# Second attention's pads, exponentials and expert tiles in another order, a root of seven steps, two expert tiles in score banks

## The chip, the cores and the metric

The kernel runs on one core of one Trainium2 chip. The metric is device time in microseconds (us), the median over several executions. The engines are TensorE (PE in the profile, PEld its weight loads), VectorE (DVE), ScalarE (ACT), GpSimd (POOL) and SyncE (SP), which here only issues DMAs.

## The reference

The input is 32 sequences of 256 tokens by 128 features. Each goes through two residual layers, and no sequence needs another one:

```
x = x + _layernorm(_L0_attn_ref(_layernorm(x), ...))   # first layer
x = x + _layernorm(_L0_ffn_ref(_layernorm(x), ...))    # second layer

# _L0_attn_ref: 16 heads of 64
q, k, v = x @ Wq, x @ Wk, x @ Wv
k, v = short_conv(k, kconv_w), short_conv(v, vconv_w)      # 4 taps over the tokens, then silu
q, k = group_rmsnorm(q, qnw, H), group_rmsnorm(k, knw, H)
cum = jnp.cumsum(log_sigmoid(x @ Wf + bf), axis=1)
scores = einsum(q, k) * scale + (cum[.., :, None] - cum[.., None, :])   # causal
out = softmax(scores) @ v
out = out / rms(out) * onw * silu(x @ Wg);  return out @ Wo

# _L0_ffn_ref: 16 heads of 8, then four experts
h = _rms(x, n1_w);  q, k = _rms(heads(wq), qn_w), _rms(heads(wk), kn_w);  v = heads(wv)
x = x + masked(softmax(causal(q @ k * HD ** -0.5)) @ v @ wo.T)
xf = _rms(x, n2_w);  wts = top-2 of softmax(xf @ gate_w.T), made to sum to 1
o0 = gelu(xf @ e0_up.T) @ e0_down.T
o1 = silu(xf @ e1_w1.T) * (xf @ e1_w2.T) @ e1_down.T
o2 = gelu(gelu(gelu(xf @ e2_l1.T) @ e2_l2.T) @ e2_l3.T) @ e2_l4.T
o3 = gelu(gelu(xf @ e3_down.T) @ e3_up.T) @ e3_out.T
return x + masked(sum of wts[:, i] * oi)
```

## The kernel before

**Blocks and stages.** A block is one sequence. It passes through four stages: X (layernorm of x, its transpose xT, the decay gates, the projections of v), A (first attention), B (second layer's norms, attention and routing) and E (experts, mix, last layernorm, store). The program is 35 segments, written out in full; a segment works on four blocks at once, X two blocks ahead of B, A one ahead, E one behind. So 31 segments have both attentions and 32 have the second one. Most products are made in fp16 with a high and a low part of each operand, three matmuls for one; "split" and "low part" (`split_hT`, `gelu_lo`, `swiglu_lo`, `split_cum`, `split_turned`) are VectorE's instructions that make the second piece.

**Order.** Nothing schedules at run time. Each engine has one list, written by hand, and takes it in order in each segment:

```
        def run(engine, *stages):
            for seg in segments:
                for block, stage in stages:
                    if block in seg.offset:
                        stage(seg)
```

An engine that waits on a semaphore therefore holds everything behind it in its list. `Signal` counts the semaphores: `seg.of(signal, n)` is the count for the block that this stage works on, `seg.at("A", signal, n)` that of stage A's block.

**Banks.** TensorE's results lie in PSUM: two work banks (ring `WORK`), two more that also take values (ring `SPARE`, pv in the profile) and two pairs of score banks (`pair_ring`: each pair of heads of either attention takes the next one). A ring lists the names in the order in which they take its banks; TensorE's `take` waits until the former user has been read (`work_freed`). `pair_ring.place` gives a pair's bank and the count of the semaphores `probs_ready` (exponentials written) and `probs_used` (values multiplied).

**Names.** In the lists, q00 to q11, k00 to k11 and g00 to g11 are halves of the first attention's projections (L1425). `tanh_kg`/`silu_kg` is the activation behind k and g (ACT L737, DVE L1080), `project_q` the copy of q (ACT L725). e2a, e2b, e2c are the three layers of expert 2, e3a and e3b those of expert 3, e0, e1a and e1b the first ones of experts 0 and 1 (PE L1651; `gelu` on ACT reads each bank twice, L878 and L879; `gelu_lo` L1308).

**Head.** `first_norm` (L1198) and `layernorm_b` (L1191) make z and h of block B, `turn_h` transposes h into hT, `split_hT` (L1204) and `qkv_b` (L1558) follow. `square_b` and `norm_b` (POOL) and `root_b` (DVE) normalize q and k of the second attention. `root` is an inverse square root on VectorE, a seed by bit shift and three Newton rounds of three instructions (L992 to L997). `pads` (L1223 to L1231) lays the heads out with gaps (k_pad, q_pad), TensorE transposes them (`turn_pads` L1571, banks kpT and qpT), and ScalarE's `copy_pads` brings them to kTb and qTb: the first quarter of each (L843 and four copies at L848), then the other three (L849 and four at L853). Pairs 0 and 1 need the first quarter, pairs 2 and 3 the next one.

**Second and third stage.** `attend_b(p)` on TensorE is scores of pair p (`scores_b` L1582 to L1587) and values of pair p - 1 (`values_b` L1605); on ScalarE it is `exps` (L780 for this attention, L777 for the first). ScalarE's table of functions has to be changed from GELU to exp ahead of them (`fetch_exp` L834) and back (L838). In between, `k_unit` and `q_unit` on TensorE transpose the first attention's k and q (kT0 to kT3, qT0 to qT3); ScalarE copies the high part (L760, L766), VectorE makes the low one (L1120, L1124), and DMAs stack them as the first attention wants them: SyncE issues those of k (`stack_k`), POOL those of q (`stack_q` L669 to L677, six for each of four units). `norm_qk` (POOL L617) normalizes q and k by `root_qk`. `stats_x` (DVE L977) and `rstd_a` (POOL L590 and L592) belong to the layernorm of the block that comes in. SyncE's list has `move_cum` (DMAs of cum's parts), the load of x and `stack_k` behind each other.

**Last stage.** A0 to A7 are the pairs of the first attention (`scores_a` L1485 to L1487). Behind them on VectorE come ao and the mix of the experts, the gates and yT; the last things in its list are `split_cum` (L1060 to L1068), `route_weights` (13 instructions, L1274 to L1302), `stats_of_o` (L977), `layernorm_o`, `stats_of_b` and `layernorm_b`.

## Time and profile before

| | us |
|---|---|
| median of 3 runs | 3385.25 (3384.72 to 3387.58) |
| the profiled execution | 3386.3 |
| its span, first to last instruction | 3384.5 |
| one full segment in it (1590.64 to 1690.65) | 100.01 |

The mean granted clock of TensorE over the span is 0.943 of full speed. The page has 59679 instructions: TensorE 21376 matmuls, VectorE 6242, ScalarE 3264, GpSimd 1664. Of its chain that ended last it names no line with a whole per cent of the span, so the time is read segment by segment. The segment that starts at 1590.64 is cut into four stretches: the head (to the last GELU read), the second stage (pads, first exponentials, to the values of pair 2), the third (the rest of the second attention beside the transposes of k and q) and the last, which begins with A0's first scores. A window row gives busy time and, in brackets, instructions of each engine, then the granted clock, the share of the DMA engines and their GB/s. In a timeline row the times are start and duration, and the bracket is the engine's idle time before it and the engine, tile and line that ended it. Busy times of neighbours overlap, since instructions are pipelined.

### The profile page before, as it was taken

The page shows a single profiled execution, that of the slowest core. Times are in us where ns is not written, and L with a number is a line of the kernel's source. Part 1 is how long each engine was busy: PE and PEld are TensorE (multiplying, and loading weights), DVE is VectorE, ACT ScalarE, POOL GpSimd, SP SyncE. Part 2 cuts the span into 40 slices and gives each one's busy share as a digit, 9 for nine tenths or more (in the row PEclk, how much of TensorE's full clock was granted, in tenths as well). Part 3 has the DMA queues.
Part 4 walks back from the last instruction along what each step waited for, and adds up shares of the span by engine and source line. Part 5 has one row for each costly group of instructions (what it writes and reads, how often), then busy time and mean ns, then how long its engine had stood idle before and what let it go on. Part 6 is the DMA issues. An engine that isn't in the chain of part 4 may idle for free. (4 is left out here: it accounts for less than half of the span.)

```text
span 3384.5 us, 59679 instructions
## 1 busy us (share of the span) xinstructions
PE 2732.6 (81%) x21376; PEld 1748.6 (52%) x21376; DVE 2332.9 (69%) x6242; ACT 1780.4 (53%) x3264; POOL 1365.5 (40%) x1664
## 2 busy tenths in 40 slices
PE   0788888888888888888888888888888888888875
PEld 0455555555555555555555555555555555545553
DVE  5557766767776667776767776666777666777664
ACT  0345555565555555554555555555555556555553
POOL 2344334444334444433444433444433444433441
PEclk9899999999999999999999999999999999999987
DMA  3111011111011111001111101111101111101110
GB/s 107 42 42 42 8 43 44 40 44 42 15 36 44 40 44 44 25 23 44 40 44 44 35 14 44 42 42 44 42 9 42 44 40 44 42 15 35 43 40 4
DMA packets 125116, 128.42 MB, mean 38 GB/s; under 512 B 30484, under 2 KB 111768, under 8 KB 124568
## 3 DMA queue, kind: packets, MB, share of 16 engines
q1 hardware_dynamic: 100248, 74.22, 7.9%
q0 software_dynamic: 24576, 50.38, 5.6%
q8 instruction: 174, 2.85, 0.3%
q14 instruction: 118, 0.97, 0.1%
HBM read 18.85 MB, written 4.98 MB: 7 GB/s over the span
## 5 line engine op out<-in xcount | busy, mean ns | idle before, releaser
L617 POOL TENSOR_TENSOR arena<-arena,root_qk 128x1024 f32<-128x1024 f32 x128 | 279.6, 2214 | 215.1 <-DVE root_qk L997 215.1
L1605 PE MATMUL pv<-probs,vb 128*32 128x256 f32 (+1 forms) x2048 | 256.6, 379 | 123.8 <-ACT probs L780 123.7
L777 ACT ACTIVATE probs<-scores 128x768 f32<-128x768 f32 x256 | 207.5, 810 | 212.3 <-PE scores L1487 209.7
L1425 PE MATMUL work<-w_k,xh 128*128 128x512 f16 x1024 | 304.9, 379 | 6.8 <-ACT vb L828 6.7
L1493 PE MATMUL pv<-probs,vs 128*65 128x256 f32 x1024 | 307.5, 382 | 0.3
L602 POOL TENSOR_TENSOR o_sb<-arena 128x512 f32<-128x512 f32 x128 | 159.0, 1242 | 284.8 <-DVE arena L1080 284.8
L737 ACT ACTIVATE tanh_a<-work 128x512 f32<-128x512 f32 x256 | 152.8, 597 | 230.2 <-PE work L1425 225.1
L789 ACT ACTIVATE tanh_b<-pv 65x512 f32<-65x512 f32 x256 | 151.6, 592 | 222.6 <-PE pv L1494 222.6
L628 POOL TENSOR_TENSOR arena<-o_sb 128x512 f32<-128x512 f32 (+1 forms) x96 | 127.0, 1323 | 295.0 <-DVE o_sb L1134 295.0
L1605 PEld LDWEIGHTS pv<-probs,vb 128*32 128x32 f32 x2048 | 110.6, 121 | 256.9 <-issue 218.4
L780 ACT ACTIVATE probs<-scores 128x768 f32<-128x768 f32 x256 | 207.7, 812 | 64.1 <-PE scores L1587 63.0
L1485 PE MATMUL scores<-arena 128*128 128x256 f16 (+1 forms) x1024 | 238.4, 246 | 0.0
L1462 PE MATMUL work<-ident,arena 128*128 128x128 f32 x1280 | 201.9, 292 | 34.5 <-DVE o_sb L1124 11.9
L1486 PE MATMUL scores<-q,k 70*128 70x256 f16 (+3 forms) x1024 | 227.5, 247 | 0.0
L1080 DVE SCALAR_TENSOR_TENSOR arena<-tanh_a,work 128x512 f32<-128x512 f32 x256 | 172.3, 683 | 67.7 <-ACT tanh_a L737 67.4
L1308 DVE TENSOR_TENSOR hid<-arena,hid 128x512 f16<-128x512 f32 x160 | 177.5, 1125 | 55.6 <-ACT hid L879 55.6
L1124 DVE SCALAR_TENSOR_TENSOR o_sb<-work,w_col,o_sb 128x256 f16<-128x256 f32 x256 | 112.0, 479 | 140.2 <-ACT o_sb L766 140.2
L1120 DVE TENSOR_TENSOR arena<-work,arena 128x512 f16<-128x512 f32 x192 | 129.0, 685 | 106.5 <-ACT arena L760 106.5
L1487 PE MATMUL scores<-mask,identb 128*128 128x128 bf16 x1024 | 199.9, 220 | 0.0
L1494 PE MATMUL pv<-probs,vs 128*65 128x128 f32 x1024 | 195.5, 273 | 0.0
L1425 PE MATMUL work<-w_k,xl 128*128 128x512 f16 x512 | 194.1, 379 | 0.0
L1462 PEld LDWEIGHTS work<-ident,arena 128*128 128x128 f32 x1280 | 145.9, 147 | 92.3 <-issue 65.1
(320 smaller groups left out, 7480.2 us busy)
## 6 DMA issues: line engine op xcount, KB each, us to landing
arena<-arena SPq DMA_DIRECT2D x512, 64.0 KB, 2.6
arena<-o_sb POOLq DMA_DIRECT2D x512, 64.0 KB, 2.4
k<-arena SPq DMA_DIRECT2D x256, 64.0 KB, 2.6
q<-o_sb POOLq DMA_DIRECT2D x256, 64.0 KB, 2.4
x_load<-in_L_attn_x SPq DMA_DIRECT2D x32, 128.0 KB, 2.1
x_keep<-in_L_attn_x SPq DMA_DIRECT2D x32, 128.0 KB, 2.1
out<-x_keep SPq DMA_DIRECT2D x32, 128.0 KB, 1.8
arena<-in_L_attn_kconv_w SPq DMA_DIRECT2D x1, 2048.0 KB
```

The lines of the kernel that those rows point to most:

```text
L617: pool.tensor_tensor(heads, heads, r, ALU.mult).then_inc(done.sem, 1)
L777: act.activation(probs[slot][:], src, ACT.Exp).then_inc(probs_ready[slot], 1)
L780: act.activation(probs[slot][:].rearrange("p i t -> p (i t)"), src, ACT.Exp)\
L1308: dve.tensor_tensor(dst[:, 1].rearrange("p c t -> p (c t)"), src[:, 0:cols], dst[:, 0].rearrange("p c t -> p (c t)"), ALU.subtract).then_i ...
L1425: last = pe.matmul(out_ap, lhs(a, j), rhs(b, j), start=start and n == 0, stop=n == total - 1)
L1462: last = pe.transpose(bank[:, i * T + t * P:i * T + (t + 1) * P], src[:, t, c * P:(c + 1) * P], ident[:])
L1485: pe.matmul(dst, k1[:, i, p, keys], q1[:, i, p, toks], start=True, stop=False)
L1486: pe.matmul(dst, k2[rows[i], i, p, keys], q2[rows[i], i, p, toks], start=False, stop=False)
L1487: last = pe.matmul(score_banks[slot][:, i, cols.start:cols.start + P], identb[:], mask[:], start=False, stop=True)
L1493: pe.matmul(dst, v(0), pr[:, i, 0:T], start=True, stop=False)
L1494: return pe.matmul(dst[:, P:T], v(1), pr[:, i, T:T + P], start=False, stop=True)
L1605: last = pe.matmul(dst, vb[:, s, head, :], flat[:, s * 2 * T + i * width:s * 2 * T + (i + 1) * width], start=s == 0, stop=s == 1)
```

## The change

Nothing of the mathematics is changed but the root: two rounds of three instructions with other constants, of which the second is a cubic one with four instructions, so a seed and seven steps where it had a seed and nine.

The tiles e3b and e2c go to the two pairs of score banks, the first bank of each, ahead of pair 0 and pair 1 (ring `SCORES`), and qkv0 and qkv1 from work to spare banks. The rest is order:

- TensorE: k01 comes ahead of e2a, k10 is cut by taps around `turn_h` and `qkv_b`, q01 and e3a come behind `qkv_b`, and the pads are transposed between e3b and e2c.
- ScalarE: `copy_pads` becomes three functions, its instructions unchanged. The first quarters come ahead of e2c's GELU, the others behind the exponentials of pair 1, and `hi_e1` behind them.
- VectorE: `layernorm_b` (h) moves from the end of a segment to behind the first silu of the next one, `first_norm` (z) and `split_cum` to behind `root_qk`, `route_weights` to ahead of `outputs_b` (there as stage E), `stats_x` from behind kT0 to behind qT1, the pads ahead of the low part of e0, and the low parts of e3b, e2c and e1 between those of kT and qT.
- POOL: the weights of q are multiplied in ahead of `norm_b`, which comes ahead of `square_k(1, 0)`; the pads no longer wait for that product.

Code lines move with it: what is L1651, L1571, L1582 to L1587 and L1605 before (experts, pads, scores, values) is L1683, L1603, L1614 to L1619 and L1637 after; L780 is L788 and L1308 is L1324.

What follows is the order of the instructions in one full segment. On TensorE, the place is between the experts' first layers and the second attention; scores0 and scores1 are the two pairs of score banks, work0 and work1 the work banks. Before:

```order
L1651 MATMUL work0<-h3a,e3_upT 128x256 x6
L1651 MATMUL work1<-hid1,e2_l3T 128x256 x12
L1571 MATMUL work0<-ident16,k_pad 128x128 x8
L1571 MATMUL work1<-ident16,q_pad 128x128 x8
L1582 MATMUL scores0<-qTb,kTb 128x512
L1583 MATMUL scores0<-mask,identb 128x2x128
L1585 MATMUL scores0<-qTb,kTb 128x256
L1587 MATMUL scores0<-mask,identb 128x256
L1582 MATMUL scores1<-qTb,kTb 128x512
```

After:

```order
L1683 MATMUL scores0<-h3a,e3_upT 128x256 x6
L1603 MATMUL work0<-ident16,k_pad 128x128 x8
L1603 MATMUL work1<-ident16,q_pad 128x128 x8
L1683 MATMUL scores1<-hid1,e2_l3T 128x256 x12
L1614 MATMUL scores0<-qTb,kTb 128x512
L1615 MATMUL scores0<-mask,identb 128x2x128
L1617 MATMUL scores0<-qTb,kTb 128x256
L1619 MATMUL scores0<-mask,identb 128x256
L1614 MATMUL scores1<-qTb,kTb 128x512
```

The transposes of the pads stand one place earlier, between the two expert tiles, and these have gone from the work banks to the score banks that pairs 0 and 1 take next.

On ScalarE, the same place; L878 and L879 (L894 and L895 after) are the two reads of a GELU tile. Before:

```order
L878 ACTIVATE arena<-work0 128x512
L879 ACTIVATE hid2<-work0 128x512
L878 ACTIVATE arena<-work1 128x512
L879 ACTIVATE hid0<-work1 128x512
L834 ACT_TABLE_LOAD
L834 ACTIVATE exp_mark<-n1w_col 128x1
L843 ACTIVATE kTb<-work0 128x256
L848 ACTIVATE qTb<-work1 32x256 x4
L849 ACTIVATE kTb<-work0 128x768
L853 ACTIVATE qTb<-work1 32x3x256 x4
L780 ACTIVATE probs0<-scores0 128x768
L890 ACTIVATE hid01<-tanh_b 128x512
```

After:

```order
L894 ACTIVATE arena<-scores0 128x512
L895 ACTIVATE hid2<-scores0 128x512
L854 ACTIVATE kTb<-work0 128x256
L860 ACTIVATE qTb<-work1 32x256 x4
L894 ACTIVATE arena<-scores1 128x512
L895 ACTIVATE hid0<-scores1 128x512
L842 ACT_TABLE_LOAD
L842 ACTIVATE exp_mark<-n1w_col 128x1
L788 ACTIVATE probs0<-scores0 128x768
L788 ACTIVATE probs1<-scores1 128x768
L864 ACTIVATE kTb<-work0 128x768
L869 ACTIVATE qTb<-work1 32x3x256 x4
```

The first quarters have moved from behind the table load to ahead of e2c's reads, and the other quarters from ahead of the exponentials of pair 0 to behind those of pair 1.

On VectorE, the low parts between the expert tiles and the turned k and q (L1308, after L1324, is an expert's low part, L1120 and L1124, after L1137 and L1141, those of kT and qT, BN_STATS on x_load is `stats_x`). Before:

```order
L1308 TENSOR_TENSOR hid2<-arena,hid2 128x512
L1308 TENSOR_TENSOR hid0<-arena,hid0 128x512
L1308 TENSOR_TENSOR hid01<-tanh_b,hid01 128x512
L1120 TENSOR_TENSOR arena<-work0,arena 128x512
L977 BN_STATS stats_a<-x_load 128x6 x2
L980 MEMSET mark 128x1
L982 BN_AGGR mv_a<-stats_a 128x2 x2
L1124 SCALAR_TENSOR_TENSOR o_sb<-work1,w_col,o_sb 128x256 x2
L1120 TENSOR_TENSOR arena<-work0,arena 128x512
L1124 SCALAR_TENSOR_TENSOR o_sb<-work1,w_col,o_sb 128x256 x2
```

After:

```order
L1215 TENSOR_SCALAR flow_b<-x1,mv_b,b1 128x128 x2
L1137 TENSOR_TENSOR arena<-work0,arena 128x512
L1141 SCALAR_TENSOR_TENSOR o_sb<-work1,w_col,o_sb 128x256 x2
L1324 TENSOR_TENSOR hid2<-arena,hid2 128x512
L1137 TENSOR_TENSOR arena<-work0,arena 128x512
L1141 SCALAR_TENSOR_TENSOR o_sb<-work1,w_col,o_sb 128x256 x2
L993 BN_STATS stats_a<-x_load 128x6 x2
L996 MEMSET mark 128x1
L998 BN_AGGR mv_a<-stats_a 128x2 x2
L1324 TENSOR_TENSOR hid0<-arena,hid0 128x512
L1137 TENSOR_TENSOR arena<-work0,arena 128x512
L1324 TENSOR_TENSOR hid01<-tanh_b,hid01 128x512
```

The three low parts of the experts have gone in between the turned tiles, z (L1215) stands ahead of kT0, and the statistics of x come behind qT1 instead of kT0.

The diff, cut to its core:

```diff
...
-ROOT_ROUNDS = 3
+CUBIC = 3.0 / 8.0
+ROOT_STEPS = 8
...
+SCORES = [("E", "e3b"), ("E", "e2c")] + ATTENTION
...
+            def weight_q(seg):
+                pool.wait_ge(qk_squared.sem, seg.of(qk_squared, 1))
...
+            def norm_b(seg):
...
-            run(pool, square_k(0, 0), square_k(0, 1), ("B", square_b), square_k(1, 0), ("B", norm_b), square_k(1, 1),
+            run(pool, square_k(0, 0), square_k(0, 1), ("B", square_b), ("B", weight_q), ("B", norm_b), square_k(1, 0), square_k(1, 1),
...
+            def copy_first_k(seg):
...
+            def copy_first_q(seg):
...
+            def copy_other_pads(seg):
...
-            run(act, project_q("q00"), tanh_kg_of("k00"), gelu_of("e2a", h2a), tanh_kg_of("k01"), ("B", copy_hT),
-                project_q("q01"), gelu_of("e3a", h3a), copy_qkv(0), copy_qkv(1), tanh_kg_of("k10"), project_q("q10"),
+            run(act, project_q("q00"), tanh_kg_of("k00"), tanh_kg_of("k01"), gelu_of("e2a", h2a), ("B", copy_hT),
+                copy_qkv(0), copy_qkv(1), tanh_kg_of("k10"), project_q("q01"), gelu_of("e3a", h3a), project_q("q10"),
                 gelu_of("e0", h0), tanh_kg_of("k11"), project_q("q11"), gelu_of("e2b", h2b), ("E", tanh_e1),
-                gelu_of("e3b", h3b), gelu_of("e2c", h2c), ("B", fetch_exp), ("B", copy_pads),
-                attend_b(0), ("E", hi_e1), attend_b(1, 2), turn("kT", k_turned, 0), attend_b(3), turn("qT", q_turned, 0), attend_b(4),
+                gelu_of("e3b", h3b), ("B", copy_first_k), ("B", copy_first_q), gelu_of("e2c", h2c), ("B", fetch_exp),
+                attend_b(0, 1), ("B", copy_other_pads), ("E", hi_e1), attend_b(2), turn("kT", k_turned, 0), attend_b(3), turn("qT", q_turned, 0), attend_b(4),
...
-                for r in range(ROOT_ROUNDS):
-                    k, last = n + 3 * r, r == ROOT_ROUNDS - 1
-                    link(dve.tensor_tensor(a, y, y, ALU.mult), k + 2)
-                    link(dve.scalar_tensor_tensor(out=a, in0=a, scalar=-0.5, in1=v, op0=ALU.mult, op1=ALU.mult), k + 3)
-                    link(dve.scalar_tensor_tensor(out=dst if last else y, in0=a, scalar=1.5, in1=y, op0=ALU.add,
-                                                  op1=ALU.mult), k + 4, not last)
+                link(dve.tensor_tensor(a, y, y, ALU.mult), n + 2)
+                link(dve.scalar_tensor_tensor(out=a, in0=a, scalar=-0.5 * CUBIC, in1=v, op0=ALU.mult, op1=ALU.mult), n + 3)
+                link(dve.scalar_tensor_tensor(out=y, in0=a, scalar=1.5 * CUBIC, in1=y, op0=ALU.add, op1=ALU.mult), n + 4)
+                link(dve.tensor_tensor(a, y, y, ALU.mult), n + 5)
+                link(dve.scalar_tensor_tensor(out=a, in0=a, scalar=CUBIC ** -2, in1=v, op0=ALU.mult, op1=ALU.mult), n + 6)
+                link(dve.scalar_tensor_tensor(out=dst, in0=a, scalar=-10.0 / 3.0, in1=a, op0=ALU.add, op1=ALU.mult), n + 7)
+                link(dve.scalar_tensor_tensor(out=dst, in0=dst, scalar=5.0, in1=y, op0=ALU.add, op1=ALU.mult), n + 8, False)
...
-                dve.wait_ge(q_weighted.sem, seg.of(q_weighted, 1))
...
-            run(dve, silu_kg("k00"), ("B", first_norm), gelu_lo("e2a", h2a), ("B", split_hT), silu_kg("k01"),
-                gelu_lo("e3a", h3a), ("A", lambda s: sum_qk(s, 0, "q")), ("A", lambda s: sum_qk(s, 0, "k")),
-                ("B", root_b), silu_kg("k10"), gelu_lo("e0", h0), silu_kg("k11"), gelu_lo("e2b", h2b), ("B", pads),
-                ("A", lambda s: sum_qk(s, 1, "q")), ("A", lambda s: sum_qk(s, 1, "k")), ("A", root_qk),
-                ("E", swiglu), gelu_lo("e3b", h3b), gelu_lo("e2c", h2c), ("E", swiglu_lo), turn("kT", k_turned, 0), ("X", stats_x), turn("qT", q_turned, 0),
-                turn("kT", k_turned, 1), turn("qT", q_turned, 1), turn("kT", k_turned, 2), turn("qT", q_turned, 2),
-                ("X", layernorm_x), turn("kT", k_turned, 3), turn("qT", q_turned, 3), ("B", outputs_b), ("E", lambda s: mix(s, (0, 1, 2, 3))), copy(0),
+            run(dve, silu_kg("k00"), ("B", layernorm_b), silu_kg("k01"), ("B", split_hT), gelu_lo("e2a", h2a),
+                ("A", lambda s: sum_qk(s, 0, "k")), ("B", root_b), silu_kg("k10"), gelu_lo("e3a", h3a), ("B", pads),
+                gelu_lo("e0", h0), silu_kg("k11"), gelu_lo("e2b", h2b), ("A", lambda s: sum_qk(s, 0, "q")),
+                ("E", swiglu), ("A", lambda s: sum_qk(s, 1, "k")), ("A", lambda s: sum_qk(s, 1, "q")), ("A", root_qk),
+                ("A", split_cum), ("B", first_norm), turn("kT", k_turned, 0), turn("qT", q_turned, 0),
+                gelu_lo("e3b", h3b), turn("kT", k_turned, 1), turn("qT", q_turned, 1), ("X", stats_x),
+                gelu_lo("e2c", h2c), turn("kT", k_turned, 2), ("E", swiglu_lo), turn("qT", q_turned, 2),
+                ("X", layernorm_x), turn("kT", k_turned, 3), turn("qT", q_turned, 3), ("E", route_weights),
+                ("B", outputs_b), ("E", lambda s: mix(s, (0, 1, 2, 3))), copy(0),
...
-                ("X", split_cum), ("B", route_weights), ("A", stats_of_o), ("A", layernorm_o), ("A", stats_of_b),
-                ("A", layernorm_b))
+                ("A", stats_of_o), ("A", layernorm_o), ("A", stats_of_b))
...
+            def project_taps(seg, name, first, end):
+
+                m, t, lo = name[0], int(name[1]), int(name[2]) * HALF
+                if first == 0:
+                    bank, full = take(seg, name)
+                else:
+                    bank, slot, _ = work_of(seg, name)
+                    full = work_filled[slot]
+                last = three(bank[:], x_cols(t, 0), lambda b, j: proj[m][:, b, j, lo:lo + HALF], list(range(first, end)),
+                             first == 0, end == TAPS)
+                if end == TAPS:
+                    last.then_inc(full, 1)
...
-            run(pe, project_a("q00", "k00"), on_x("e2a", l1), project_a("k01"), ("B", turn_h), project_a("q01"),
-                on_x("e3a", e3d, P), qkv_b(0), qkv_b(1), project_a("k10", "q10"), on_x("e0", up0),
-                project_a("k11", "q11"), deeper("e2b", l2, "e2a", h2a), on_x("e1a", up1), on_x("e1b", up2),
-                deeper("e3b", e3u, "e3a", h3a), deeper("e2c", l3, "e2b", h2b), ("B", turn_pads),
+            def taps_of(name, first, end):
+                return "A", lambda s: project_taps(s, name, first, end)
+
+            run(pe, project_a("q00", "k00", "k01"), on_x("e2a", l1), taps_of("k10", 0, 1), ("B", turn_h),
+                taps_of("k10", 1, 3), qkv_b(0), qkv_b(1), taps_of("k10", 3, 4), project_a("q01"), on_x("e3a", e3d, P),
+                project_a("q10"), on_x("e0", up0), project_a("k11", "q11"), deeper("e2b", l2, "e2a", h2a),
+                on_x("e1a", up1), on_x("e1b", up2), deeper("e3b", e3u, "e3a", h3a), ("B", turn_pads),
+                deeper("e2c", l3, "e2b", h2b),
...
```

`project_taps` makes one projection in pieces of its four taps in the same bank. Other lines of the diff only follow the moves: the two other lists of rings, waits that count by the stage they now stand in, and the count of a root's semaphore.

## Rows read from the trace of the kernel before

**Rows 1.** The page, part 1: busy time, share of the span, instructions of each engine.

```profile
PE 2732.6 (81%) x21376; PEld 1748.6 (52%) x21376; DVE 2332.9 (69%) x6242; ACT 1780.4 (53%) x3264; POOL 1365.5 (40%) x1664
```

**Rows 2.** Windows, one full segment in four stretches: stretch, length, busy times, clock, DMA.

```profile
1590.64:1615.00 24.36, 21.39 (x130) 11.77 (x128) 18.69 (x57) 13.28 (x28) 9.67 (x10) 1.00 0.05 14
1615.00:1629.30 14.30, 7.56 (x53) 3.86 (x52) 12.15 (x22) 11.39 (x19) 8.72 (x4) 0.76 0.01 1
1629.30:1642.26 12.96, 11.84 (x102) 7.57 (x101) 7.46 (x20) 9.73 (x19) 10.67 (x22) 1.00 0.66 172
1642.26:1690.65 48.39, 42.68 (x393) 30.41 (x391) 33.16 (x97) 21.14 (x37) 12.92 (x17) 1.00 0.09 24
```

**Rows 3.** Waits of TensorE: total us, times, longest us.

```profile
PE pv L1605 <- ACT probs L780: 123.7, 32, 4.2
```

**Rows 4.** Timeline of TensorE in the head.

```profile
1590.63 0.59 PE L1425 MATMUL pv<-w_q,xh 128*128 128x512 f16 x2
...
1594.62 0.83 PE L1651 MATMUL pv<-xfT,e_l1T 128*128 128x256 f16 x6 [0.58 <-DVE x L1170]
...
1600.69 0.50 PE L1651 MATMUL pv<-xfT,e_downT 128*128 128x256 f16 x3 [1.68 <-DVE hT L1204]
...
1612.18 0.83 PE L1651 MATMUL pv<-xfT,e_w2T 128*128 128x256 f16 x6 [0.48 <-ACT hid L879]
```

**Rows 5.** Timeline of TensorE in the second stage.

```profile
1616.24 0.61 PE L1571 MATMUL work<-ident,q_pad 128*128 128x128 f16 x8 [0.70 <-ACT hid L879]
1618.64 0.38 PE L1582 MATMUL scores<-qTb,kTb 128*128 128x512 f16 x1 [1.79 <-ACT kTb L843]
...
1624.31 1.49 PE L1605 MATMUL pv<-probs,vb 128*32 128x256 f32 x8 [4.20 <-ACT probs L780]
...
1629.30 0.84 PE L1605 MATMUL pv<-probs,vb 128*32 128x256 f32 x8
```

**Rows 6.** Timeline of ScalarE in the second stage.

```profile
1615.02 0.60 ACT L878 ACTIVATE arena<-work 128x512 f32<-128x512 f32 x1 [0.23 <-PE work L1651]
1615.51 0.59 ACT L879 ACTIVATE hid<-work 128x512 f16<-128x512 f32 x1
1616.12 1.28 ACT L834 ACT_TABLE_LOAD   x1
...
1617.79 1.55 ACT L848 ACTIVATE qTb<-work 32x256 f16<-32x256 f16 x4
1619.36 0.81 ACT L849 ACTIVATE kTb<-work 128x768 f16<-128x768 f16 x1
1620.07 3.26 ACT L853 ACTIVATE qTb<-work 32x768 f16<-32x768 f16 x4
1623.36 0.81 ACT L780 ACTIVATE probs<-scores 128x768 f32<-128x768 f32 x1
```

**Rows 7.** Timeline of VectorE at the segment's end.

```profile
1587.73 0.27 DVE L1060 CAST c_parts<-xn 16x256 f16<-16x256 f32 x1
...
1591.91 0.49 DVE L977 BATCH_NORM_STATS2 stats_o<-pv 128x6 f32<-128x128 f32 x2
```

**Rows 8.** Third stage: timelines of VectorE and POOL; DMA issues, page, part 6.

```profile
1630.17 0.48 DVE L977 BATCH_NORM_STATS2 stats_a<-x_load 128x6 f32<-128x128 f32 x2
...
1635.52 0.88 DVE L1124 SCALAR_TENSOR_TENSOR o_sb<-work,w_col,o_sb 128x256 f16<-128x256 f32 x2 [1.46 <-ACT o_sb L766]
...
1631.93 0.62 POOL L669 DMA_DIRECT2D q<-o_sb  x1
...
1634.58 0.52 POOL L677 DMA_DIRECT2D arena<-o_sb  x1
...
q<-o_sb POOLq DMA_DIRECT2D x256, 64.0 KB, 2.4
```

**Rows 9.** Instructions of line 1308: ns min, median, max; first and last start.

```profile
L1308 DVE TENSOR_TENSOR hid<-arena,hid x160: 676/710/2385, 289.8 to 3370.6; 128x512 f16<-128x512 f32 x160
```

**Rows 10.** Groups by line, VectorE: busy us, mean ns, idle us before them.

```profile
L996 DVE SCALAR_TENSOR_TENSOR root_qk<-root_qk 128x64 f32<-128x64 f32 x96 | 21.6, 225 | 3.3
```

137 lines of the change are left out of this document (71 added, 66 removed).

## The prediction

> **What bounds the kernel now.** I read the busy shares first. TensorE (PE in the views) is busy 81% of the span, more than any other engine [rows 1], so a gain has to come out of its idle time or its slow time. The four stages of one full segment say where that is: they add up to 100.01 us, and TensorE is busy 21.39 of 24.36 us in the head, 7.56 of 14.30 in the second stage, 11.84 of 12.96 in the third and 42.68 of 48.39 in the last [rows 2]. The second stage, from the pads to the third pair of the second attention, loses 6.7 us of the segment's 16.5 idle ones and is the only one whose granted clock is under 1.00 (0.76). Then the waits: the largest that TensorE has in steady work is for the first exponentials, 123.7 us in 32 times, once per segment [rows 3].
>
> The timeline of that stretch shows why [rows 5, 6]. Before the exponentials of pair 0 start at 1623.36, ScalarE (ACT) has run the second GELU tile, a table load (1.28), the first quarter of both pads (L843, L848, 1.55 for the queries) and then the other three quarters (L849 0.81, L853 3.26). TensorE stands 0.70 for a bank that the GELU reads, 1.79 for the first pads and 4.20 for the exponentials. After the 4.20 the values of pair 0 take 1.49 where those of pair 2 take 0.84: half clock (1.2 GHz) against full (2.4 GHz), after an idle engine.
>
> I count time t from the segment's first projection (1590.63) [rows 4]. Before: last GELU tile read from 24.4, exponentials of pair 0 at 32.7, values of pair 2 at 38.7, first attention's scores (A0) at 51.6, next segment at 100.0. The sum is made on this profiled execution (3386.3 us, span 3384.5), 1 us above the median of the runs.
>
> **The change part by part.**
>
> *Head, 0.9 to 2.9 us earlier, I take 2.0.* The tile e2a now stands behind k01, so its wait of 0.58 for the previous residual goes; the chain to hT loses 1.68 of waiting [rows 4], since the normalization h comes straight after the first silu, the z copy (two instructions) leaves its place between h and the split of hT, and the split stands ahead of the low part of e2a. Also split_cum and the routing weights, 1587.73 to 1591.91 or 4.18 us of VectorE (DVE), no longer stand between yT and the statistics of o [rows 7]; attn_out ends near 1590.8, so the residual's chain starts 1.1 earlier. New waits: q10 needs the bank that q01 leaves, and ScalarE reads q01 only after two qkv tiles and one tanh, about 1.0 (an estimate, from reads of 0.60 that start 0.49 apart, as in rows 6). e1b waits 0.48 before [rows 4] and about 0.67 after. 2.26 less 1.2 is 1.1; the rest is the restart after each wait that goes. The bounds are 0.9 (q10 dearer) and 2.9 (no new wait).
>
> *Pads ready early, 0 us.* The root has 8 instructions where it had 10; one link lasts 225 ns and the next starts 0.26 later [rows 10], so 0.5 us less in each of the two long roots. The query weights' product leaves the chain behind the root. With silu k10 and the low part of e3a ahead of them, the pads are done near t 18, and TensorE asks near 20.9: 3 us of cover, after which each us late costs one.
>
> *Exponentials first, 6.3 us earlier.* e3b ends at 20.9, its two reads at 22.2; the first pads run until 23.9, while TensorE does e2c; e2c's reads end at 25.0, table load and mark 1.4: pair 0 starts at 26.4 against 32.7. Check by subtraction: the 4.00 of the other pads (1619.36 to 1623.36) go behind, 2.0 came from the head [rows 6]. Without a bank to wait for, the 0.70 goes; instead scores of pair 1 wait until e2c is read out of their bank (25.05), a gap of 1.3, and the values of pair 0 wait 1.8 (27.4).
>
> *What the other pads now hold back.* They stand behind the exponentials of pair 1 and run 27.9 to 31.8. Scores of pair 2 need the second of the four query copies (30.2), so TensorE, in order, stands 2.1 with the values of pair 1 queued behind; pair 3 needs the last (31.8). The exponentials of pair 2 start after the small high part of e1 at 32.35 and end at 33.2. So values of pair 2 start at 33.3 at the earliest, 5.4 before the old time. Three gaps of 1.3 to 2.1 replace 1.79 and 4.20: idle time in the stretch stays large, and I let the clock fall to half again until pair 3. Scores, values and transposes cost 1.7 more, as before (0.65 of it for one piece of values, 1.49 less 0.84 [rows 5]); 1.2 of that lies under the wait for pair 2. Values of pair 2 start at 33.8; the lead is 4.85.
>
> *What the middle gives back, about 1.1 us.* VectorE has to take the low parts of e3b, e2c and e1 there now, next to split_cum and z, and the statistics of x move from behind kT0 to behind qT1. Those matter: POOL's reciprocal root waits for them, and behind it in POOL's queue stand all 24 DMAs of q, which A0 needs (six for its first two pairs). From the statistics' start to the first DMA it is 1.76 (1630.17 to 1631.93), the sixth is issued 2.65 later (1634.58) and lands in 2.4: 6.8 [rows 8]. Before, qT1's low part ended at t 45.8 and the statistics were long done. After, it ends near 40.9 (45.8 less the lead), and A0 cannot start before 47.7. TensorE by its own order comes at 47.85: kT3's transpose needs kT2's low part, which stands behind the statistics and e2c, a wait of 1.5. Both paths meet, so removing one alone would free little. The routing weights (13 small instructions, some 2.4 of the 4.18 in rows 7) delay ao, but TensorE turns ao only after A0, A1 and the first values, about 50.8 against 51.2.
>
> *The queue of SyncE.* The cum DMAs wait for split_cum, now after root_qk (t near 29), and behind them stand the loads of x and the stacking of k. k is not turned before 33.9, so I cost this at 0; each us of split_cum beyond 32 would move the k DMAs by one.
>
> *Tail, 0.* From A0 on the order is the old one: 48.4 us.
>
> **Sum.** A0 at 47.85 against 51.63: 3.8 per segment. With half clock a little beyond pair 3 it is 3.4; I take 3.6. Times 31 segments with both attentions is 112, and 3 more for the 32nd, which has only the second one: 3386.3 less 115 is 3271.
>
> **Rivals.**
>
> *The clock stays full.* The longest gap is 2.1 instead of 4.20, so the fall may not come. Then values of pair 2 start at 33.3, A0 at 47.4, 4.2 per segment: 3386.3 - 130 - 3 = 3253. Against it: idle and busy pieces in the stretch are mixed as they are today. The Trainium skill ("TensorE: Matmul & The Clock Gate", Why this matters for your kernels) advises against idle gaps between bursts because the clock drops after them; by that rule a shorter longest gap speaks for this rival, and the trace agrees so far that the half clock follows the 4.20.
>
> *VectorE becomes the middle's bound.* It gets some 4.5 us more there: three low parts and the routing. A low part costs 0.68 alone and up to 2.39 beside POOL (L1308, 676 to 2385 ns [rows 9]), and norm_qk runs beside it until t 36. If the routing's 2.4 shows in full, less the 0.3 of cover, 3.6 falls to 1.5 per segment: 3386.3 - 47 = 3340. For it: VectorE's busy share is already next to TensorE's. Against it: in the third stage it works 7.46 of 12.96 us [rows 2].
>
> *Slower: the statistics of x.* If the head and the exponentials bring nothing (first pads on ScalarE's path before the table load, a late low part of e2b), qT1 is still low at 45.7, and A0 waits for DMAs until 52.6, 1.0 after the old time: 3386.3 + 32 = 3418. It decides at 44.8 (51.6 less 6.8): every us that qT1 comes after that is lost.
>
> *Nothing in sum.* A lead of 1 us, taken back by the same DMAs: 3386.
>
> **How the numbers follow.** Forecast (2.6 to 5 per segment) 0.58, clock stays 0.12, VectorE bound 0.15, nothing 0.05, slower 0.10. Anything within 0.2%, about 7 us, is what a measurement of this kernel can hardly tell from no change. Faster is 0.85, same 0.05, slower 0.10. The range has to hold the first two and most of the third: from 4.9 per segment (3235) to 1.6 (3335); beyond it lie about 2 in 10.
>
> **What would show it.** Right: exponentials of pair 0 near t 26 with the other pads behind pair 1; waits of TensorE for DVE hT near zero; its wait on L1605's successor down from 3.9 to about 1.8 per segment; new waits at pair 2's scores (about 2), at the last transposes of k (about 1.5) or at A0 for q's DMAs; a segment of about 96.4. Wrong: a granted clock of 1.00 in the second stage (first rival), idle TensorE in the third stage growing by over 3 us per segment (second), A0 waiting for DMAs at t 51 or later (third), or a wait of q10 well above 1.

## The result and the profile after

The changed kernel takes 3340.7 us (median of 4 runs, 3327.8 to 3347.9) against 3386.4 before: ratio 0.9862, 95% interval 0.9838 to 0.9885, 46 us faster. The forecast was 3271, with a range of 3235 to 3335: the direction was right, the gain less than half of the 115 us expected, and the time lies 6 us outside the range.

The page's busy times (part 1), to be read beside [rows 1]:

```profile
PE 2749.3 (82%) x21376; PEld 1789.8 (54%) x21376; DVE 2392.6 (72%) x6050; ACT 1783.7 (53%) x3264; POOL 1329.5 (40%) x1664
```

VectorE has 192 instructions less (two for each of 96 roots) and is busy 60 us longer, so some of its instructions have become slower.

The segment that starts at 1575.33, cut at the same events as [rows 2] but with output_a, the last 48 matmuls, as a stretch of its own (columns as there):

```profile
1575.33:1599.80 24.47, 22.51 (x148) 13.09 (x145) 20.12 (x50) 15.57 (x35) 9.01 (x10) 1.00 0.00 1
1599.80:1614.00 14.20, 10.02 (x64) 5.42 (x64) 13.79 (x24) 11.75 (x18) 7.89 (x4) 0.76 0.01 3
1614.00:1625.33 11.33, 8.34 (x71) 5.23 (x69) 8.25 (x27) 7.17 (x14) 6.87 (x13) 1.00 0.57 153
1625.33:1670.60 45.27, 40.00 (x342) 27.72 (x343) 31.15 (x89) 20.84 (x36) 17.02 (x25) 1.00 0.16 43
1670.60:1674.80 4.20, 4.19 (x49) 4.20 (x50) 0.00 (x0) 0.32 (x2) 0.00 (x0) 0.62 0.02 4
```

In the third stretch TensorE idles 3.0 us (11.33 less 8.34) where it idled 1.1 before (12.96 less 11.84, [rows 2]). Output_a, the output projection of the first attention, takes 4.20 us at a mean clock of 0.62, so in part at half clock (1.2 GHz). The same 48 matmuls of the kernel before, ahead of the segment that the prediction walked, are this window:

```profile
1587.97:1590.64 2.67, 2.67 (x49) 2.67 (x50) 2.36 (x12) 0.30 (x2) 0.00 (x0) 1.00 0.04 11
```

TensorE's waits of the whole run (total us, times, longest), to be read beside [rows 3]:

```profile
PE work L1494 <- DVE arena L1137: 59.8, 62, 3.7
PE pv L1575 <- DVE arena L1137: 58.4, 32, 1.9
...
PE pv L1637 <- ACT probs L788: 46.8, 31, 1.5
PE scores L1614 <- ACT hid L895: 38.8, 31, 1.3
...
PE pv L1443 <- ACT arena L734: 25.5, 30, 0.8
...
PE scores L1517 <- DMA arena<-o_sb: 17.3, 23, 3.4
```

The exponentials cost 46.8 us instead of 123.7, 1.5 a time (forecast 1.8), and the new wait of q10 (L734) is 0.85 each (forecast 1.0). First in the list now stands a wait that the kernel before did not have: the transposes of k and q (L1494) wait for VectorE's low parts of kT (L1137).

The same story in t, us from the segment's first projection, means over 29 full segments of each trace (the segment that the prediction walked, 100.0 long, is one of the short ones; the mean is 100.7):

| event | before | after | forecast |
|---|---|---|---|
| pads transposed | 24.3 | 20.85 | 20.9 |
| values of pair 0 | 33.65 | 27.3 | 27.4 |
| scores of pair 2 | 35.1 | 30.2 | 30.2 |
| values of pair 2 | 39.3 | 34.35 | 33.8 |
| statistics of x | 39.9 | 42.0 | 40.9 |
| A0, first attention's scores | 52.25 | 49.7 | 47.85 |
| output_a | 98.0 | 95.2 | |
| next segment | 100.7 | 99.1 | 96.4 |

Up to the scores of pair 2 the walk holds to 0.1 us. The lead is the "before" column less the "after" column: 4.9 at the values of pair 2, 2.5 at A0 and 1.6 at the segment's end. 1.6 x 31 is 50 us, near the measured 46. So two things ask for a cause: what takes 2.4 us of the lead between pair 2 and A0, where the forecast gave back 1.1, and what takes 0.9 behind A0, where the forecast had 0.

VectorE and GpSimd in that stretch of the segment at 1575.33, timelines:

```profile
1603.54 0.27 DVE L1077 CAST c_parts<-xn 16x256 f16<-16x256 f32 x1
1603.85 2.10 DVE L1079 TENSOR_TENSOR xn<-xn,c_parts 16x256 f32<-16x256 f32 x1
1605.97 1.88 DVE L1081 CAST c_parts<-xn 16x256 f16<-16x256 f32 x1
1607.88 2.00 DVE L1083 TENSOR_TENSOR xn<-xn,c_parts 16x256 f32<-16x256 f32 x1
1609.92 1.88 DVE L1085 CAST c_parts<-xn 16x256 f16<-16x256 f32 x1
...
1612.24 0.67 DVE L1137 TENSOR_TENSOR arena<-work,arena 128x512 f16<-128x512 f32 x1
...
1617.53 0.49 DVE L993 BATCH_NORM_STATS2 stats_a<-x_load 128x6 f32<-128x128 f32 x2
...
1603.77 7.89 POOL L622 TENSOR_TENSOR arena<-arena,root_qk 128x1024 f32<-128x1024 f32 x4 [7.91 <-DVE root_qk L1015]
...
1619.65 0.62 POOL L677 DMA_DIRECT2D q<-o_sb  x1
...
1622.31 0.52 POOL L685 DMA_DIRECT2D arena<-o_sb  x1
```

The first instruction of split_cum starts before norm_qk (L622) and takes 0.27. The four behind it take 1.88 to 2.10 each, one beside each of norm_qk's four pieces of 1.97. At the segment's end the first took the same 0.27 [rows 7], and the second takes 0.41 there (e1, below). The split needs 8.3 us (1603.54 to 1611.80) instead of 1.8, and kT0's low part (L1137), which stands behind it, is done at t 37.6. It is so in every segment:

```profile
L1079 DVE TENSOR_TENSOR xn<-xn,c_parts x32: 2091/2095/2120, 128.9 to 3190.1; 16x256 f32<-16x256 f32 x32
```

The Trainium skill ("SBUF — State Buffer", Who interferes with whom) says that VectorE and GpSimd share one pair of ports, held as an exclusive lock for a whole instruction: a VectorE instruction with two inputs in SBUF contends there with a GpSimd instruction that reads SBUF, a VectorE cast in a two-port mode with any, and the loser blocks until the other is done. The rows agree: one of the split's instructions for each piece of norm_qk, none inside one.

The change also took instructions away from there. The low part of e1 (`hid<-tanh_b,hid`), which stood beside norm_qk before (a median of 2383 ns for 32 of them), takes 682 ns at its new place. In sum over the run the split costs VectorE 207 us more, the low parts of the experts 86 less and the roots 41 less.

The split holds SyncE's queue as well (timeline of its DMA issues):

```profile
1611.87 0.34 SPq L489 DMA_DIRECT2D c_scratch<-c_parts  x1
...
1614.67 0.40 SPq L478 DMA_DIRECT2D x_load<-in_L_attn_x  x1
...
1615.62 0.47 SPq L506 DMA_DIRECT2D arena<-arena  x1
```

And TensorE, those of its waits that are not in the rows of before:

```profile
1600.42 0.38 PE L1614 MATMUL scores<-qTb,kTb 128*128 128x512 f16 x1 [1.25 <-ACT hid L895]
...
1602.64 1.50 PE L1637 MATMUL pv<-probs,vb 128*32 128x256 f32 x8 [1.51 <-ACT probs L788]
1605.48 0.59 PE L1614 MATMUL scores<-qTb,kTb 128*128 128x512 f16 x1 [1.35 <-issue]
...
1613.06 0.63 PE L1494 MATMUL work<-ident,arena 128*128 128x128 f32 x4 [0.70 <-DVE arena L1137]
...
1619.62 0.63 PE L1494 MATMUL work<-ident,arena 128*128 128x128 f32 x4 [1.40 <-DVE arena L1137]
...
1625.33 0.27 PE L1517 MATMUL scores<-arena 128*128 128x256 f16 x1 [0.55 <-DMA arena<-o_sb]
...
1670.61 4.35 PE L1575 MATMUL pv<-wo_a,arena 128*128 128x128 f16 x48 [1.83 <-DVE arena L1137]
```

Three gaps in the second stage, then 0.70 for kT0's low part, 1.40 for kT2's (forecast 1.5), 0.55 for q's DMAs, and 1.83 ahead of output_a. Output_a is slow (over 3.2 us) behind that last wait in 21 of the 29 segments. The wait is in the kernel before too, 58.4 us in 32 times, but there output_a is slow in 1 of 29.

### The profile page after: what moved, and what is told of

Same layout as the page of the kernel before. It is cut to its first block and busy times, and to the rows that moved or that the text cites. A ratio compares the mean times of both kernels' runs of the same rounds, so it can differ in the third digit from the quotient of the medians.

```text
span 3341.3 us, 59519 instructions
## 1 busy us (share of the span) xinstructions
PE 2749.3 (82%) x21376; PEld 1789.8 (54%) x21376; DVE 2392.6 (72%) x6050; ACT 1783.7 (53%) x3264; POOL 1329.5 (40%) x1664
## 5 line engine op out<-in xcount | busy, mean ns | idle before, releaser
L622 POOL TENSOR_TENSOR arena<-arena,root_qk 128x1024 f32<-128x1024 f32 x128 | 252.5, 2002 | 244.1 <-DVE root_qk L1015 244.1
L1637 PE MATMUL pv<-probs,vb 128*32 128x256 f32 (+1 forms) x2048 | 256.5, 379 | 46.9 <-ACT probs L788 46.8
L1494 PE MATMUL work<-ident,arena 128*128 128x128 f32 x1280 | 208.5, 297 | 88.2 <-DVE arena L1137 59.8
L1494 PEld LDWEIGHTS work<-ident,arena 128*128 128x128 f32 x1280 | 149.7, 150 | 149.0 <-issue 121.5
L788 ACT ACTIVATE probs<-scores 128x768 f32<-128x768 f32 x256 | 204.0, 809 | 7.6 <-PE scores L1619 6.4
L1637 PEld LDWEIGHTS pv<-probs,vb 128*32 128x32 f32 x2048 | 110.6, 121 | 174.4 <-issue 135.6
L607 POOL TENSOR_TENSOR o_sb<-arena 128x512 f32<-128x512 f32 x128 | 139.3, 1088 | 143.5 <-DVE arena L1097 143.5
L1526 PEld LDWEIGHTS pv<-probs,vs 128*65 128x65 f32 x1024 | 141.6, 138 | 82.0 <-issue 2.3
L1614 PE MATMUL scores<-qTb,kTb 128*128 128x512 f16 x256 | 107.2, 419 | 86.0 <-issue 47.2
L1575 PE MATMUL pv<-wo_a,arena 128*128 128x128 f16 x1536 | 128.0, 263 | 58.4 <-DVE arena L1137 58.4
```

The source lines that it names most:

```text
L622: pool.tensor_tensor(heads, heads, r, ALU.mult).then_inc(done.sem, 1)
L788: act.activation(probs[slot][:].rearrange("p i t -> p (i t)"), src, ACT.Exp)\
L1494: last = pe.transpose(bank[:, i * T + t * P:i * T + (t + 1) * P], src[:, t, c * P:(c + 1) * P], ident[:])
L1526: return pe.matmul(dst[:, P:T], v(1), pr[:, i, T:T + P], start=False, stop=True)
L1637: last = pe.matmul(dst, vb[:, s, head, :], flat[:, s * 2 * T + i * width:s * 2 * T + (i + 1) * width], start=s == 0, stop=s == 1)
```

## The experiments

Two theories for the way to A0. CHAIN: the split beside norm_qk makes everything behind it late (SyncE's loads, kT0's low part), the statistics of x with it, and the chain from these to q's DMAs sets A0. FULL, which is the prediction's second rival in a wider form: VectorE simply has too much work there. A third, CLOCK, is about output_a: its matmuls are slow because the clock falls in the wait ahead of them. The edits are against the changed kernel unless said otherwise. Times in t are again means over 29 segments; the medians have their ratio to the kernel before.

| run | values of pair 2 | statistics | A0 | output_a | next | us | ratio (95%) |
|---|---|---|---|---|---|---|---|
| changed kernel | 34.35 | 42.0 | 49.7 | 95.2 | 99.1 | 3340.7 | 0.986 (0.984, 0.989) |
| e1 split at end | 34.6 | 41.8 | 49.7 | 95.2 | 98.4 | 3315.9 | 0.979 (0.978, 0.981) |
| e2 filled output_a | 34.6 | 42.1 | 49.9 | 95.4 | 98.1 | 3307.9 | 0.977 (0.976, 0.978) |
| e3 before, filled | 39.3 | 39.9 | 52.25 | 98.0 | 100.7 | 3384.8 | 1.000 (0.999, 1.001) |
| e4 other pads first | 37.0 | 44.0 | 51.7 | 97.2 | 100.4 | 3387.5 | 1.000 (1.000, 1.001) |
| e5 e2, split, statistics | 34.2 | 35.1 | 47.6 | 92.9 | 95.6 | 3228.4 | 0.954 (0.952, 0.955) |
| e6 split, statistics, two low parts, waits by unit | 34.85 | 35.2 | 48.25 | 92.9 | 95.6 | 3221.6 | 0.952 (0.950, 0.953) |
| e7 e5, filled second stage | 33.25 | 34.4 | 46.7 | 92.0 | 94.7 | 3200.0 | 0.945 (0.944, 0.946) |
| e8 e2, old root | 34.65 | 42.2 | 50.0 | 95.9 | 98.6 | 3327.7 | 0.983 (0.981, 0.984) |
| e9 e2, statistics alone | 34.8 | 41.5 | 53.8 | 99.1 | 101.8 | 3420.9 | 1.011 (1.009, 1.012) |
| e10 e7, waits by unit for output_a's filling | 33.25 | 34.4 | 46.7 | 91.3 | 94.0 | 3177.3 | 0.938 (0.937, 0.940) |
| e11 e2, filled second stage | 33.25 | 42.0 | 49.8 | 95.2 | 97.8 | 3302.2 | 0.975 (0.974, 0.977) |
| e12 e5, other pads first | 37.05 | 37.6 | 50.5 | 95.8 | 98.5 | 3319.4 | 0.980 (0.979, 0.982) |

**e1, the split of cum back at the segment's end.**

```diff
-                ("A", split_cum), ("B", first_norm), turn("kT", k_turned, 0), turn("qT", q_turned, 0),
+                ("B", first_norm), turn("kT", k_turned, 0), turn("qT", q_turned, 0),
...
-                ("A", stats_of_o), ("A", layernorm_o), ("A", stats_of_b))
+                ("X", split_cum), ("A", stats_of_o), ("A", layernorm_o), ("A", stats_of_b))
```

> The changed kernel with one part undone: VectorE splits cum at the segment's end again, between yT and the statistics of o, where it now idles 4.65 us; nothing else moves. Theory POOL: the five instructions of the split take 8.3 us after root_qk (0.27 to 0.41 each elsewhere, 1.88 to 2.10 there) because GpSimd's norm_qk runs beside them; that makes the low part of kT0 late and TensorE waits 0.70 for it. Then the split takes 1.5 us again, the wait of 0.70 goes, the first attention's scores come 0.7 earlier, 0.7 x 31 = 22 us: about 3319. Theory FULL (VectorE has too much work in the middle, whatever runs beside it, and the last low parts and the statistics of x set the scores): the wait of 1.40 and the one for q's DMAs grow by as much, about 3340. If the split has its 8 us at the new place too, theory POOL falls.

3315.9, close to what theory POOL expected, and yet not for its reason. The line of the split is fast again and the wait for low parts shrinks (instructions of line 1079, then waits of TensorE):

```profile
L1079 DVE TENSOR_TENSOR xn<-xn,c_parts x32: 411/414/415, 110.4 to 3133.8; 16x256 f32<-16x256 f32 x32
...
PE work L1494 <- DVE arena L1137: 36.9, 32, 1.2
...
PE scores L1517 <- DMA arena<-o_sb: 21.3, 24, 3.1
```

But A0 stays at 49.7: the 0.7 that TensorE no longer waits for kT0 it waits elsewhere. The statistics of x still start at 41.8, now without any help from the split: the load of x lands at t 3.6 here, and what they stand behind is qT1's low part, which ends at 41.9. VectorE is not short of time either. Ahead of kT0's low part it stands idle for ScalarE's copy:

```profile
1598.72 0.69 DVE L1137 TENSOR_TENSOR arena<-work,arena 128x512 f16<-128x512 f32 x1 [4.17 <-ACT arena L768]
```

The segment is shorter because output_a is slow in 10 of 29 segments instead of 21. A total that agrees with a theory proves little; the event at which the theory acts has to be looked at. So the split was slow beside norm_qk and is fast away from it, and this alone did not set A0.

**e2 and e3, TensorE kept busy ahead of output_a** with seven matmuls that nothing reads ("filled"), in the changed kernel and in the one before:

```diff
             def output_a(seg):
+                nxt = segments[seg.n + 1] if seg.n + 1 < len(segments) else None
+                if nxt is not None and "A" in nxt.offset:
+                    idle_bank, slot, n = work_of(nxt, "k00")
+                    pe.wait_ge(work_freed[slot], n)
+                    for _ in range(7):
+                        pe.matmul(idle_bank[:], wo_a[:, 0, 0, :], proj["k"][:, 0, 0, 0:HALF], start=True, stop=True)
```

> The changed kernel with seven matmuls of 512 columns added in the wait of 1.83 us that TensorE has before output_a; they write the bank that k00 takes next and nothing reads them. Theory CLOCK: in most segments (24 of 31) the granted clock falls to half behind that wait and output_a's 48 matmuls take 4.3 us instead of 2.7; with the engine busy the clock stays at full, 1.3 us a segment on the mean, 40 us: about 3301. Rival (the 4.3 us have another reason, or the fall comes from elsewhere and stays): about 3341, or later by what the added matmuls hold up (0.1 a segment, 3344).

> The kernel before with the same seven matmuls in the same wait. There output_a takes 2.7 us in 30 of 31 segments, though the wait is the same 1.9 us. Theory CLOCK: there is no fall to take away, so 3386 within 5 us (one fall less, 1.5). Rival (the added matmuls help or harm by themselves, whatever the clock): the same step as in the changed kernel, 40 us or 3.

33 us less in the changed kernel, 1.6 in the one before (interval 0.9986 to 1.0005). Output_a of the filled kernel, the window of one segment:

```profile
1653.93:1656.60 2.67, 2.67 (x48) 2.67 (x49) 0.00 (x0) 0.30 (x2) 0.00 (x0) 1.00 0.00 0
```

It is slow in none of 29 segments. The four runs lie between 3307.1 and 3310.9, where the changed kernel's spread over 20 us. Its fastest run had a mean granted clock of 0.948 and its slowest one of 0.942, so I take it that the number of slow output_a differs from run to run; only one run was profiled. CLOCK holds; I use the filled kernel as the base for what follows, to have this noise out.

**e4, the other pads ahead of the exponentials.**

```diff
-                attend_b(0, 1), ("B", copy_other_pads), ("E", hi_e1), attend_b(2),
+                ("B", copy_other_pads), attend_b(0, 1), ("E", hi_e1), attend_b(2),
```

> The changed kernel with one part undone: ScalarE copies the other three quarters of the pads (4.0 us) ahead of the exponentials of pairs 0 and 1 again; the rest stays. As the prediction priced this part the 4.0 come back but for the wait of pair 2 for those copies (2.1 at most): values of pair 2 two to three us later, 60 to 95 us in sum, 3400 to 3435. Rival (VectorE sets the middle, so what the exponentials gain is mostly lost again before the first attention's scores): values of pair 2 about 1.2 later, those scores 0.4 to 1.2 later, 12 to 37 us: 3353 to 3378.

47 us back, between the two times expected: without this part the rest of the change gains nothing. The wait for the exponentials is larger than before the change:

```profile
PE pv L1637 <- ACT probs L788: 174.2, 32, 5.5
```

**e5 and e9, the statistics of x.** Their place is the edit of both; e5, shown here, has e1's edit as well:

```diff
-                ("A", split_cum), ("B", first_norm), turn("kT", k_turned, 0), turn("qT", q_turned, 0),
-                gelu_lo("e3b", h3b), turn("kT", k_turned, 1), turn("qT", q_turned, 1), ("X", stats_x),
+                ("B", first_norm), turn("kT", k_turned, 0), ("X", stats_x), turn("qT", q_turned, 0),
+                gelu_lo("e3b", h3b), turn("kT", k_turned, 1), turn("qT", q_turned, 1),
```

> The changed kernel with the matmuls that fill the wait ahead of output_a (3307.9 us with these alone), the split of cum at the segment's end and the statistics of x behind kT0 again. Theory CHAIN (the first attention's scores A0 are set by the chain statistics of x, reciprocal root on GpSimd, six DMAs of q, landing, which lasts 7.7 us from the statistics' start at t 42.1): the statistics start near t 38, their chain ends near 45.7, and TensorE's own order sets A0: less the wait for the DMAs (0.6), for kT0's low part (0.7) and half of the one for kT2's (0.7), A0 at 47.9 instead of 49.9; 2.0 x 31 = 62 us: about 3246. Rival (something else comes just as late, the DMAs of k or the loads behind them in SyncE's queue): A0 at 49 or later, 3280 to 3308.

> The changed kernel with filled output_a (3307.9 us with that alone) and the statistics of x behind kT0 again, while the split of cum stays behind root_qk. Theory QUEUE (the split, slow beside norm_qk, holds SyncE's queue: it ends at t 36.4, the store of its parts and four DMAs come next, x is loaded only then and is there near t 41.7): the statistics can't start before that at either place, so in the earlier place VectorE stands 4 us at them with the low parts of qT0 and all later ones behind it: A0 2 to 4 us later than with them behind qT1, 3370 to 3430. Rival (the statistics are late only because they stand behind qT1's low part): A0 0.6 to 1.3 earlier, 3265 to 3290.

79 us less with both moved, 113 more with the statistics moved alone. In e9 VectorE stands for the load of x (its waits):

```profile
DVE stats_a L993 <- DMA x_load<-in_L_attn_x: 123.8, 31, 4.9
```

In e5 no wait of A0's scores for q's DMAs is left in TensorE's list, and of the one for low parts this:

```profile
PE work L1494 <- DVE arena L1137: 17.1, 30, 0.6
```

So the chain from the statistics of x sets A0: from them to A0 it is 7.7 us in the changed kernel (42.0 to 49.7), in e1 (7.9) and in e4 (44.0 to 51.7). CHAIN is right about that and half right about the start, which has two bounds of the same size. The slow split holds x back through SyncE's queue, so that its load lands at t 41.5; and qT1's low part, behind which the change put the statistics, ends near 42. Lifting one bound does not help, and only lifting both does: A0 is at 49.9 with both (e2), 49.7 without the first (e1), 53.8 without the second (e9, where VectorE's list stands still for the load) and 47.6 without either (e5). FULL falls: in e1 VectorE idles in the middle and A0 does not move, and in e5 the middle has all of its work but the split (1.8 us where it is undisturbed), in another order, and A0 comes 2.3 earlier.

**e6, the version without added matmuls.** Split and statistics as in e5, and:

```diff
-                gelu_lo("e2c", h2c), turn("kT", k_turned, 2), ("E", swiglu_lo), turn("qT", q_turned, 2),
-                ("X", layernorm_x), turn("kT", k_turned, 3), turn("qT", q_turned, 3), ("E", route_weights),
...
+                gelu_lo("e3b", h3b), turn("kT", k_turned, 1), gelu_lo("e2c", h2c), turn("qT", q_turned, 1),
+                turn("kT", k_turned, 2), turn("qT", q_turned, 2),
+                ("X", layernorm_x), turn("kT", k_turned, 3), ("E", swiglu_lo), turn("qT", q_turned, 3), ("E", route_weights),
...
-                wait_used(pe, seg, [f"yT{u}" for u in range(4)])
...
+                        if t == 0 and c % 2 == 0:
+                            pe.wait_ge(*used(seg, f"yT{c // 2}"))
```

> The changed kernel with four parts moved and no added matmuls: the split of cum at the segment's end, the statistics of x behind kT0, the low part of e2c ahead of that of qT1 and the one of e1 ahead of that of qT3 (both where VectorE idles for ScalarE), and in output_a a wait for each unit of yT where its first product needs it instead of one for all four. Theory CHAIN: A0 at 47.2 (0.7 more than with the low parts in their old place, since kT2's low part is no longer behind e2c's), output_a starts 0.8 earlier and its wait of 1.83 shrinks to about 1, so that the clock should not fall there: 3307.9 less 31 x (2.7 + 0.8) = about 3200. Rival (A0 set by something that these don't touch): 3260 to 3300.

3221.6, 22 more than expected. The waits by unit (yT is what output_a multiplies, in four units) do what they should: 44.6 us from A0 to output_a instead of 45.3, no slow output_a. But A0 is at 48.25, 0.6 later than in e5; the values of pair 2, ahead of the moved low parts, are already 0.65 later. The code up to there is the same, but the clock is not. These windows are one segment of e5 and one of e6, t 26.8 to 28.8 and t 33.6 to 35.6 in each:

```profile
1545.91:1547.91 2.00, 1.49 (x8) 0.64 (x8) 1.83 (x8) 2.00 (x4) 0.38 (x1) 0.50 0.00 0
1552.71:1554.71 2.00, 2.00 (x18) 1.19 (x17) 1.12 (x5) 1.35 (x2) 2.00 (x2) 1.00 0.07 19
...
1542.16:1544.16 2.00, 0.84 (x8) 0.46 (x8) 1.83 (x8) 2.00 (x4) 0.36 (x1) 1.00 0.00 0
1548.96:1550.96 2.00, 2.00 (x10) 0.83 (x9) 1.00 (x3) 1.23 (x2) 2.00 (x2) 0.50 0.00 0
```

In e5 the half clock lies on a stretch in which TensorE is in part idle (1.49 of 2.00 us), in e6 on one in which it is busy throughout, and there it does 10 matmuls (last row) where e5 does 18 (second row). What shifts the half clock no run shows. From the values of pair 2 to A0 it is 13.4 us in both, so the low parts' new places bring nothing that shows up to A0.

**e7 and e11, the second stage filled**, with e5's order and with the change's own:

```diff
+            def busy(seg, count):
+                wait_used(pe, seg, ["e1a", "e1b"] if "E" in seg.offset else ["q10", "q11"])
+                pe.wait_ge(o_copied.sem, seg.at("B", o_copied, PAIRS))
+                for _ in range(count):
+                    pe.matmul(out_banks[1][:], wo_a[:, 0, 0, :], proj["k"][:, 0, 0, 0:HALF], start=True, stop=True)
```

with busy(5) ahead of the scores of pair 1, busy(6) ahead of the values of pair 0 and of the scores of pair 2.

> As the run with filled output_a, split of cum and statistics moved, with matmuls added in the second stage too (5 ahead of the scores of pair 1, 6 ahead of the values of pair 0, 6 ahead of the scores of pair 2, in gaps of 1.25, 1.51 and 1.35 us; they write the second value bank before its own first write and nothing reads them). This is the prediction's first rival: if the half clock there follows those gaps, it goes, and the values of pair 2 come at 33.3 to 33.5 instead of 34.5. Where TensorE's own order sets A0 by now, that is up to 1.1 a segment, 34 us less than the same kernel without them. If VectorE or a DMA still sets A0, the values come earlier and the waits behind grow by as much: no change. If the clock falls all the same, the added matmuls at half clock take 1 us more each gap and it is slower.

> The changed kernel with filled output_a and the three fillings of the second stage, cum and statistics where the change put them. The values of pair 2 come at 33.3 instead of 34.6, as they do with cum and statistics moved. Theory CHAIN (the split beside norm_qk and what hangs on it set A0): nothing of it arrives there, 3308 within 8. The prediction's first rival as it stood (the clock decides A0): 1.1 to 1.3 a segment, 3270.

The second stage of e7, with the same length as in the window of after above:

```profile
1531.89:1546.09 14.20, 12.80 (x95) 6.91 (x94) 9.16 (x25) 13.29 (x21) 10.15 (x10) 1.00 0.14 34
```

The clock stays at 1.00 (0.76 after) and the values of pair 2 come at 33.25, to the tenth what the prediction's first rival says. With the order of e5 this is worth 28 us. With the change's order it is worth 6, and the wait for low parts takes up the rest:

```profile
PE work L1494 <- DVE arena L1137: 93.5, 65, 3.7
```

That is 93.5 instead of 51.9 in e2. So the clock alone could not have brought that rival's time in this kernel: TensorE's own order was not what set A0.

**e8, the old root.**

```diff
-CUBIC = 3.0 / 8.0
-ROOT_STEPS = 8
+ROOT_ROUNDS = 3
+ROOT_STEPS = 10
...
```

and the three rounds of the root as they were.

> The changed kernel with the matmuls that fill the wait ahead of output_a (3307.9 us with these alone) and the root of before (seed and nine steps instead of seven). The prediction gives the pads 3 us of cover, so 0.5 us later in that root costs nothing; the other long root ends 0.5 later, GpSimd's norm_qk and the split of cum with it, and so the low part of kT0. If the chain from there through the low part of qT1 and the statistics of x sets A0: up to 0.5 a segment, 3308 to 3324. If the shorter root carries more than that (pads without cover): above 3330.

20 us more. Pads and A0 do not move, so neither long root costs anything there. The 0.5 us a segment lie between A0 and output_a (45.9 instead of 45.4): the third root, root_o (of the first attention's output), stands on the path to yT. The prediction had not priced it.

**e12, the other pads first where the chain of the statistics does not set A0.** The edit is e4's, on e5.

> Filled output_a, split of cum at the segment's end, statistics of x behind kT0 (3228.4 us), and the other pads ahead of the exponentials of pairs 0 and 1. This prices the change's main part where TensorE's own order sets A0. The values of pair 2 come 2.6 later, as they did in the changed kernel, and A0 with them: 81 us, about 3309. By the prediction's own walk (4.0 less the waits of pair 2 and 3) it is 3.35 a segment, 3332. If VectorE takes up the difference here too, 1.5 a segment as before, 3275.

91 us more, 2.9 a segment in values of pair 2 and in A0 alike. This is the price of the change's main part where nothing takes it back; the prediction's walk, as the expectation reads it, said 3.35.

**e10, what these add up to.** Split and statistics as in e5, second stage as in e7, and e6's waits by unit.

> Split of cum at the segment's end, statistics of x behind kT0, the three fillings of the second stage, and output_a with a wait for each unit of yT instead of filled: each of these has been measured apart. With the first three 3200 us; the waits by unit brought 0.7 a segment (from A0 to output_a 44.6 instead of 45.3), 32 x 0.7 = 22: about 3178. If output_a's clock falls again without its filling, 1.3 a segment comes on top: 3215.

3177.3 us, 1 us from the sum, 6.2% faster than before the change and 4.9% faster than the change. Its busy times:

```profile
PE 2750.3 (87%) x21920; PEld 1770.3 (56%) x21920; DVE 2241.9 (71%) x6050; ACT 1777.7 (56%) x3264; POOL 1305.9 (41%) x1664
```

VectorE is busy 151 us less than in the changed kernel with the same 6050 instructions.

## Why the prediction was wrong

**Head and pads: right.** Pads at 20.85, the wait for hT gone, q10's new wait 0.85 for 1.0, no cost of the pads.

**Exponentials first: right.** Values of pair 0 at 27.3 for 27.4, scores of pair 2 at 30.2 as forecast; three gaps of 1.25, 1.51 and 1.35 replace the two old waits. The clock was half for longer than allowed: values of pair 2 at 34.35 for 33.8, and at 33.25 with the gaps filled (e7). A miss of 0.5. That the lead there is 4.9 and the forecast said 4.85 is luck: the mean segment before has these values at 39.3, the one walked at 38.7.

**What the middle gives back: the step that failed.** The prediction named the right chain, statistics of x, root, DMAs of q, A0, and this chain does set A0. But it gives back 2.4 us of the lead instead of 1.1, since both of its terms were too small. Its start was 42.0 for 40.9. Half of that is there already at the values of pair 2, and it is not the split's doing alone: without it, in e1, the start is 41.8. Its length was 7.7 for 6.8. In means, the first DMA is issued 2.1 behind the statistics instead of 1.76, the sixth 2.8 behind the first instead of 2.65, it lands in 2.5 instead of 2.4, and A0 starts 0.3 after that, for which the prediction had no term. 1.1 and 0.9 are the 2.0 us from 47.7, where the prediction had this chain end, to 49.7. "Both paths meet, so removing one alone would free little" is what e1 shows: the wait for kT0 goes, and A0 waits for the DMAs instead.

**The queue of SyncE, 0: wrong too, but hidden behind the same start.** The prediction let split_cum end near t 29 and said that each us beyond 32 would move the DMAs. It ended at 36.4. I had the price in hand, 0.68 alone and up to 2.39 beside GpSimd [rows 9], and used it for the low parts, which the change moves away from norm_qk, but not for the four instructions that it moves beside it. With 2 us each the split ends at 29 + 7, the loads of x start at 39.3, and the statistics can't start before 41.5 (e9). As qT1's low part holds them to nearly 42 as well, the wrong 0 does not show by itself (e1). It shows in e9, where the statistics stand early and A0 comes 6.2 us later than in e5.

**Tail, 0: wrong by 0.9 us a segment.** From A0 to the next segment it was 48.5 before and 49.3 after. From output_a to the next segment it is 1.1 more on the mean, by the clock, 33 us in all (e2). The prediction looked for the clock in the second stage alone, though the wait of 1.9 ahead of output_a stood in the trace of before. From A0 to output_a it is 0.25 less on the mean. In 26 of the 29 segments it is 45.3 or 45.4 instead of 45.7, which is what the shorter root_o gives (45.7 again in e8). But two segments take 47.9 and 48.0. In these GpSimd stands 2.1 us between the second and the third of q's DMAs, for nothing that the profile shows, A0 comes at 51.6 and 51.7, and the clock falls behind its wait. Of the first of the two, a row of GpSimd, one of TensorE and the window behind it:

```profile
1124.25 0.52 POOL L680 DMA_DIRECT2D arena<-o_sb  x1 [2.08 <-issue]
...
1128.52 0.37 PE L1517 MATMUL scores<-arena 128*128 128x256 f16 x1 [2.37 <-DMA arena<-o_sb]
...
1128.52:1137.00 8.48, 8.48 (x85) 7.18 (x86) 0.29 (x1) 2.49 (x4) 6.94 (x14) 0.65 0.72 193
```

The kernel before has such stops of GpSimd too, of up to 2.6 us, but there the sixth of q's DMAs is issued 7.5 us ahead of A0 on the mean, and A0 does not wait for them.

**The rivals.** The second one gave 3340, which is the measured time, by luck. It made the routing weights show in full, but these (1623.92 to 1626.5) run beside the last transposes and A0, and TensorE waits for what hangs on them in one segment only (0.8 us). Its sign, idle TensorE in the third stage growing by over 3 us, did not come: it grew by 1.9. What came true of it is that VectorE's instructions beside GpSimd get slow; that they alone do not set A0 is what e1 shows. The third one, DMAs of q as what A0 waits for, is what set A0, without making it slower than before; e9 shows the slower side of it, 3420.9 with A0 at 53.8, by the load of x instead of a late qT1. With 1.9 and 0.9 taken from the 3.6, the sum is 0.8 a segment, 3358, and with the mean segment in place of the one walked, which was 0.7 shorter, 1.5 and 3337.

## What to carry to other kernels

- Before an instruction is moved, look at what GpSimd does at the new place: four small VectorE instructions beside a long GpSimd product took a GpSimd piece each (2 us for 0.3 to 0.4), and what waits for them, DMA queues included, moved with them.
- When a lead shrinks on its way, follow it event by event (here pair 2, statistics, A0, output_a) in every run. e1 met the expected total while the event that it was made for did not move.
- Where two bounds hold the same event, undoing one shows nothing (e1) or does harm (e9). Undo both before either is called innocent (e5).
- An idle wait of TensorE that no one is late for can still cost, by the clock of the matmuls behind it; filling it with matmuls that nothing reads shows at once how much (33 us ahead of output_a, 28 in the second stage).

## What was not expected of the hardware

The same wait ahead of output_a, 1.9 us at the longest in both kernels, is followed by a slow output_a in 1 of 29 segments before, in 21 after and in 10 with the split moved. Where the waits by unit make it 1.1 to 1.25 us, none is slow (e6, e10). What decides it the runs don't show; that it goes when the wait is filled they do. In the second stage three gaps of 1.25 to 1.51 us among short work bring the same mean of 0.76 as waits of 0.70, 1.79 and 4.20 did [rows 2, 5].
